# Four and three route buffers in the second and third walk of a graph kernel, with the route's lag set to 0

### Which function is being tuned?

```python
def _graph_conv(h, s, d, W, b, norm_src, norm_dst):     # layer 0, twice (conv1, conv2)
    h = h * norm_src
    m = jax.ops.segment_sum(h[s], d, num_segments=N)
    m = m * norm_dst
    return m @ W + b
...
    msgs = edge_weight[:, None] * h[edge_src]           # layer 1 (msg)
    agg = jax.ops.segment_sum(msgs, edge_dst, num_segments=N_NODES)
...
    out = jax.ops.segment_sum(h_src * attn[:, None], tgt, num_segments=num_nodes)    # layer 2 (cos), tgt is src
...
    rst = jax.ops.segment_sum(msg, dst, num_segments=N_NODES)                        # layer 3 (gat)
...
x = _layernorm(x + _L0_gnn_ref(x, src, dst, ...), axis=-1)
x = _layernorm(x + _L1_gnn_ref(x, L1_gnn_W, L1_gnn_b, edge_weight, src, dst), axis=-1)
x = _layernorm(x + _L2_gnn_ref(x, edge_index_t, L2_gnn_kernel), axis=-1)
x = _layernorm(x + _L3_gnn_ref(src, dst, x, ...), axis=-1)
```

### What does the change do?

`ROUTED` gets a fourth entry, the number of buffers of `tile_hot`, `lane_far`, `lane_hi` and `lane_lo`: 2 in conv1, 4 in conv2, 3 in msg. The further `tile_hot` buffers and all lane buffers become tensors of their own in each walk. `ROUTE_LAG` goes from 3 to 0 in conv2 and msg and stays 4 in conv1. The waits on `routed` follow the number of buffers. `block_of` takes its length from the registers, which are as many as before.

```diff
-ROUTED = {"conv1": (2, 0, True), "conv2": (8, 2 * (T - 1), False), "msg": (6, 2 * (T - 1) + 8 * T, False)}
-ROUTE_LAG = {"conv1": 4, "conv2": 3, "msg": 3}
+ROUTED = {"conv1": (2, 0, True, 2), "conv2": (8, 2 * (T - 1), False, 4), "msg": (6, 2 * (T - 1) + 8 * T, False, 3)}
+ROUTE_LAG = {"conv1": 4, "conv2": 0, "msg": 0}
...
-            per_turn, first_column, late = ROUTED[name]
+            per_turn, first_column, late, slots = ROUTED[name]
...
+            if routes:
+                tile_hots = [tile_hot[:, k, :] for k in range(2)]
+                tile_hots += [sb(f"{name}_tile_hot{k}", [P, KT], F16, scope)[:, :] for k in range(2, slots)]
+                lane_far = sb(f"{name}_lane_far", [P, slots, P], F32, scope)
+                lane_hi = sb(f"{name}_lane_hi", [P, slots, P], F16, scope)
+                lane_lo = sb(f"{name}_lane_lo", [P, slots, P], F16, scope)
...
+            def slot_free(t, c, k):
+
+                n = route_column(t, c, k)
+                return n - k if late and k < slots else n - slots + 1
...
-                if c % HU == 0:
-                    eng.load(regs, block_row[0:1, bass.ds(t * U + c, HU)])
-                return eng.snap(regs[c % HU], min_val=0, max_val=NB - 1)
+                if c % len(regs) == 0:
+                    eng.load(regs, block_row[0:1, bass.ds(t * U + c, len(regs))])
+                return eng.snap(regs[c % len(regs)], min_val=0, max_val=NB - 1)
...
-                                ins = pe.matmul(bank[RB + q][:, 0:size], lane[:, k % 2, :], tile_hot[:, k % 2, a:a + size], start=False, stop=True,
+                                ins = pe.matmul(bank[RB + q][:, 0:size], lane[:, k % slots, :], tile_hots[k % slots][:, a:a + size], start=False, stop=True,
...
-                                if late or not first or k >= 2:
-                                    if not (late and k < 2):
-                                        dve.wait_ge(routed.handle, routed.at(n - 1))
-                                    else:
-                                        dve.wait_ge(routed.handle, routed.at(route_column(t, c, 0)))
-                                dve.tensor_scalar(tile_hot[:, k % 2, :], space["tiles_h"][:, :], tile_of[:, bass.ds(first_column + n, 1)], None,
+                                if late or not first or k >= slots:
+                                    dve.wait_ge(routed.handle, routed.at(slot_free(t, c, k)))
+                                dve.tensor_scalar(tile_hots[k % slots], space["tiles_h"][:, :], tile_of[:, bass.ds(first_column + n, 1)], None,
...
-                                    if late or not first or k >= 2:
-                                        act.wait_ge(routed.handle, routed.at(n - 1 if not (late and k < 2) else route_column(t, c, 0)))
+                                    if late or not first or k >= slots:
+                                        act.wait_ge(routed.handle, routed.at(slot_free(t, c, k)))
```

More of the change, by code:

```diff
@@ L238, in edge_space @@
     take("tail", "tile_hot", KT, F16)
-    take("tail", "lane_far", 2 * P)
-    take("tail", "lane_hi", P, F16)
-    take("tail", "lane_lo", P, F16)
     take("tail", "hot_hi", RC * NB, BF16)
@@ L255, in edge_space @@
     space["hot_hi"] = space["hot_hi"].rearrange("p (g c b) -> p g c b", g=2, c=RC)
-    for name in ("lane_far", "lane_hi", "lane_lo"):
-        space[name] = space[name].rearrange("p (s l) -> p s l", s=2)
     return space
@@ L1067, in layers @@
         space[k] for k in ("tile_of", "lane_of", "code_hi", "code_lo", "hi_src", "tile_hot", "hot_hi", "place"))
-    lane_far, lane_hi, lane_lo = (space[k] for k in ("lane_far", "lane_hi", "lane_lo"))
     prefix = bank[2][:, 0:NB]
+    iota_far = bank[3][:, 0:P]
     def walk(name, key, rows, width, kind):
@@ L1390, in set_lanes @@
                                         act.sem_inc(waits_passed.handle, 1)
-                                    act.activation(lane_far[:, k % 2, :], space["lane_mid"][:, :], ACT.Abs,
+                                    act.activation(lane_far[:, k % slots, :], space["lane_mid"][:, :], ACT.Abs,
                                                    bias=lane_of[:, column]).then_inc(lane_far_set.handle, 1)
-                                    if late or not first or k >= 2:
-                                        act.wait_ge(routed.handle, routed.at(n - 1 if not (late and k < 2) else route_column(t, c, 0)))
+                                    if late or not first or k >= slots:
+                                        act.wait_ge(routed.handle, routed.at(slot_free(t, c, k)))
                                         act.sem_inc(waits_passed.handle, 1)
                                     act.wait_ge(lane_far_set.handle, lane_far_set.at(n + 1))
-                                    act.activation(lane_hi[:, k % 2, :], lane_far[:, k % 2, :], ACT.Relu, bias=code_hi[:, column],
+                                    act.activation(lane_hi[:, k % slots, :], lane_far[:, k % slots, :], ACT.Relu, bias=code_hi[:, column],
                                                    scale=-float(P << LOWBITS)).then_inc(lanes_set.handle, 1)
-                                    act.activation(lane_lo[:, k % 2, :], lane_far[:, k % 2, :], ACT.Relu, bias=code_lo[:, column],
+                                    act.activation(lane_lo[:, k % slots, :], lane_far[:, k % slots, :], ACT.Relu, bias=code_lo[:, column],
                                                    scale=-float(P)).then_inc(lanes_set.handle, 1)
```

### What did one profiled run look like?

How to read it: one execution, slowest core, us unless ns; L and a number is a source line. 1 busy time by engine, 2 the same in 40 slices (tenths; PEclk the granted TensorE clock), 3 DMA queues, 4 the chain that set the end, 5 groups by cost and what they waited for, 6 DMA issues and landing times. The chain is left out here.

```text
span 13907.9 us, 287709 instructions
## 1 busy us (share of the span) xinstructions
PE 9797.8 (70%) x54289; PEld 6373.7 (46%) x54290; DVE 8762.4 (63%) x35577; ACT 4355.2 (31%) x15647; POOL 8589.9 (62%) x8833
## 2 busy tenths in 40 slices
PE   4556666666666666667777773677777578888887
PEld 4433333343333333344444442555555356666666
DVE  5566666664444444465555556777777667777777
ACT  0011001023333333332222221333333246666653
POOL 0067777755666666627777771677777447777750
PEclk9766666669999999979999995889989668888889
DMA  0132222222222222212222221222222334444430
GB/s 21 52 83 77 76 76 77 76 76 68 64 64 64 64 64 64 64 37 53 53 53 53 53 53 29 51 54 54 54 54 54 38 89 107 108 107 108 108 83 18
DMA packets 622431, 903.90 MB, mean 65 GB/s; under 512 B 309405, under 2 KB 448957, under 8 KB 622132
## 3 DMA queue, kind: packets, MB, share of 16 engines
q0 software_dynamic: 367040, 816.32, 23.5%
q1 hardware_dynamic: 255348, 87.11, 2.5%
HBM read 845.50 MB, written 59.83 MB: 65 GB/s over the span
## 5 line engine op out<-in xcount | busy, mean ns | idle before, releaser
L1169 POOL DMA_INDIRECT conv_got<-rows_conv,conv_record x3520 | 3459.4, 983 | 1814.4 <-issue 994.3
L1371 DVE TENSOR_TENSOR sums<-sums,bank 128x128 f32 (+3 forms) x8800 | 2769.2, 315 | 1413.2 <-PE bank L1256 1131.5
L1209 PE MATMUL bank<-sums 128*128 128x512 f16 x14064 | 3375.4, 363 | 0.0
L1310 DVE TENSOR_SCALAR sums<-sums 128x1760 f16<-128x1760 f16 x1758 | 1200.4, 683 | 2216.4 <-PE bank L1209 2211.7
L1256 PE MATMUL bank<-conv_got,conv_hot 128*128 128x128 bf16 (+1 forms) x10560 | 1341.4, 244 | 1601.8 <-DVE conv_hot L1321 1143.8
L1169 POOL DMA_INDIRECT cos_got<-rows_cos,cos_record x1760 | 1667.0, 947 | 813.7 <-issue 499.9
L1169 POOL DMA_INDIRECT msg_got<-rows_msg,msg_record x1760 | 1723.9, 979 | 683.9 <-issue 524.1
L1169 POOL DMA_INDIRECT gat_got<-rows_gat,gat_record x1760 | 1677.3, 953 | 543.1 <-issue 428.9
L1256 PEld LDWEIGHTS bank<-conv_got,conv_hot 128*128 128x128 bf16 x10560 | 801.9, 105 | 2328.1 <-DVE conv_hot L1321 1397.3
L1397 ACT ACTIVATE sums<-sums 128x128 f16<-128x128 f32 x1758 | 706.3, 402 | 3535.4 <-PE bank L1209 3507.0
L1209 PEld LDWEIGHTS bank<-sums 128*128 128x128 f16 x14064 | 1275.9, 101 | 953.5 <-issue 118.5
(11 more groups left out here) (330 smaller groups left out, 15392.0 us busy)
## 6 DMA issues: line engine op xcount, KB each, us to landing
conv_got<-rows_conv,conv_record POOLq DMA_INDIRECT x3520
msg_got<-rows_msg,msg_record POOLq DMA_INDIRECT x1760
cos_got<-rows_cos,cos_record POOLq DMA_INDIRECT x1760
gat_got<-rows_gat,gat_record POOLq DMA_INDIRECT x1760
rows_gat<-gat_rows_rows SPq DMA_DIRECT2D x98, 130.0 KB, 2.1
rows_conv<-first_part SPq DMA_DIRECT2D x14, 672.0 KB, 4.4
conv_record<-records_dst SPq DMA_DIRECT2D x440, 16.0 KB
rows_cos<-cos_rows_rows SPq DMA_DIRECT2D x98, 65.0 KB, 1.9
```

Source lines behind the costliest of these rows:

```text
L1169: pool.indirect_dma_start(out=got[:, s, 0:width], out_offset=None, in_=rows, in_offset=bass.IndirectOffsetOnAxis(ap=record[s // HU][:, s % ...
L1209: ins = pe.matmul(bank[RB + q][:, 0:size], lane[:, k % 2, :], tile_hot[:, k % 2, a:a + size], start=False, stop=True, skip_group_check=True)
L1310: dve.tensor_scalar(tile_hot[:, k % 2, :], space["tiles_h"][:, :], tile_of[:, bass.ds(first_column + n, 1)], None, ALU.is_equal).then_inc( ...
L1371: dve.tensor_tensor(row, row, bank[banks[s % len(banks)]][:, 0:row.shape[-1]].unsqueeze(1), ALU.add).then_inc(added.handle, 1)
```

### How fast was the old version?

| what | before |
|---|---|
| median of 3 runs | 13925.76 us (13908.6 to 13926.77) |
| the profiled execution's own time | 13910.05 us |
| its span in the profile | 13907.9 us |
| busy TensorE (PE) | 9797.8 us, 70% |
| busy VectorE (DVE) | 8762.4 us, 63% |
| busy GpSimd (POOL) | 8589.9 us, 62% |
| busy ScalarE (ACT) | 4355.2 us, 31% |
| mean granted clock of TensorE | 0.864 |

### What happened to the run time?

The kernel now needs 2.5% less time.

The kernel takes 13568.69 us (13559.99 to 13573.74, 4 runs) where the kernel before takes 13925.15 us in the same series, 0.9746 of it, with a 95% interval of 0.9729 to 0.9763. The forecast was 13420 us with 13360 to 13530 us: the way is right, the gain of 356 us is smaller than the 505 us forecast, and the time lies 39 us above the range.

A forecast was written before the change was run, and what follows sets the result against it. The second walk was taken to become bound by GpSimd's gathers; 13926 us less 500 for that walk and 5 for the msg walk gives 13420 us, with 13360 to 13530 us 8 times in 10.

The forecast's parts named there:

- the ring: Second walk: with two buffers, VectorE and TensorE wait for each other, about 1.1 us idle per column; the change opens it.
- The next limit: Second walk: once VectorE may run ahead, GpSimd's gathers set the pace, needing 0.957 us and 0.27 us of issue each.
- the pace itself: Second walk: a gather every 1.275 us instead of 1.57 us, near the cos walk's 1.26 and the msg walk's 1.28 us.
- the term: Second walk's saving: 1760 x (1.57 - 1.275) us is 519 us, taken as 500 us.
- the 19 us that were kept back for waits on records: Second walk: of 519 us computed only 500 us were taken, as some waits for records would stay.
- The second failed step: Msg walk: already at the gathers' pace, so its third buffer brings about nothing, 0 to 20 us.
- 5 us saved: Msg walk: the amount subtracted in the sum for its third buffer, from a range of 0 to 20 us.
- The way to a slower time that was named: Second walk: TensorE stays at 1.2 GHz and binds it at some 3400 us, kernel about 14570 us; slower given 0.02.

### Why was the prediction wrong by 149 us, though the ring was read rightly?

**The main cause of the gain: the ring of the second walk.** The prediction said that TensorE and VectorE waited for each other there and that this, not any engine's work, set the pace: `tile_hot`, VectorE's f16 one-hot over 1760 columns for a column of edges, waited for TensorE's route (its products with `tile_hot`) of two columns earlier, and that route was done three slots late. That holds. The second walk's gathers spanned 2748.4 us before and 2327.1 us after, 421.3 us less, which is more than the whole gain of 356 us; VectorE's wait for routes fell from 483.6 to 0.0 us in 1000 us of the walk. Either half of the change does it: with lag 0 and two buffers the walk spanned 2247.0 us, with four buffers and a lag of 3 it spanned 2324.5 us.

**The next limit: the gathers.** It said that GpSimd's gathers would set the pace next. That holds too: within 1000 us of the second walk 229.7 of GpSimd's 230.6 us of idle time are issue.

**The step that failed: the pace itself.** The prediction took 1.275 us per gather for the second walk, between the paces of the cos and the msg walk, and 500 us for the term. The walk goes at 1.323 us and gave 421 us. The mean length of a gather was treated as GpSimd's own, and it isn't: a `tile_hot` that runs at the wrong moment lengthens it, up to 1388 ns in the second walk after, where the median is 947 ns. With `tile_hot` cut to two columns and everything else kept, the mean gather of the second walk fell from 1018 to 948 ns and the walk from 2327.1 to 2203.2 us. Before the change the ring kept it mostly at harmless moments, so the mean of 957 ns showed little of it: of its 880 starts in that walk 210 fell into long waits of GpSimd, 2.5 us and more after a gather's start, 216 came within 0.2 us after a gather's start, and 350 came 0.6 to 0.8 us after one, where the next gather took 967 ns on the mean. Two smaller slips stand beside it. Issue was read as 0.27 us per gather, but the row's 171.7 us of it leave out the gathers that waited for something else; from gather to gather GpSimd is idle for 0.30 us; this one didn't enter the sum. And the pace before, 1.57 us in 1000 us of the walk, is 1.562 us over the whole of it. So the 79 us missing of the 500 are 84 us from the pace after and 13 us from the pace before, less the 19 us that were kept back for waits on records and not needed: 0.9 us of such waits were left in 1000 us.

**The second failed step: "the msg walk is already at the gathers' pace, so its third buffer brings about nothing".** The premise held, the conclusion didn't: the walk got 75.5 us longer, from 2258.9 to 2334.4 us. Its gathers grew from 979 to 1022 ns because `tile_hot`, freed from its wait for a route (387.4 us in 1000 us before, none after), moved: 657 of its 660 starts had come within 0.5 us after a gather's start, and now 443 come 0.8 to 1.2 us after it, shortly before the next one's. With the msg walk's two buffers and lag of 3 put back alone the walk spanned 2255.4 us, and the kernel took 0.9694 of the time before instead of 0.9746. The two steps, 79 us of the 500 us and 80 us from 5 us saved to 75.5 us lost, make 159 us, the whole miss and 10 us more; other stages gave 4 us, and between the medians the gain is 6 us larger than between the spans.

**The clock.** The way to a slower time that was named, TensorE at its lower level, 1.2 GHz, didn't come: in both walks the granted clock is 1.00, which is 2.4 GHz, with TensorE busy 0.84 and 0.76 of the time.

The Trainium skill says in "SBUF — State Buffer", section "Who interferes with whom", that a VectorE instruction in a mode that uses both port pairs locks GpSimd out of the pair that they share, the later of the two being blocked for the whole instruction of the earlier, and that `tensor_scalar` can enter such a mode; the section "SBUF: two separate sides" warns that GpSimd can't write the descriptors of its DMAs meanwhile. The trace agrees that the two collide: a gather goes from 0.95 to 1.36 us when `tile_hot` starts 0.14 us before it. It doesn't bear out a block for the whole instruction, and the measurement decides: a gather of 0.95 us and a `tile_hot` of 0.68 us wholly inside it both kept their lengths. That the ports are the way by which they collide no run here shows; that `tile_hot` is what lengthens the gathers of the second and the msg walk is shown.

### What carries over to other kernels?

Before an engine's pace is taken as the next limit, ask whether its mean duration in the old schedule was free of collisions that the new one brings about; sort its instructions by what runs beside them, and look at the spread (in the msg walk before, a median gather of 945 ns beside a longest of 1254 ns was a sign) rather than at the mean alone. In this kernel's stages paced by GpSimd's gathers, a long f16 VectorE instruction had good and bad moments, and a wait off the critical path was what kept it at a good one. Where two edits each open the same ring, try each alone: here two buffers with lag 0 in the second walk, or the msg walk left as it was, were each 0.5% of the kernel's time better than the whole. No run put the two together.

### What did the runs show of the hardware?

A gather of 128 rows takes 0.945 us of GpSimd with 0.30 us to the next one, in all five walks (medians of 944 to 947 ns, with rows of 512 to 1040 bytes), as long as nothing holds it up. Its length depends on when a `tile_hot` of 0.68 us runs beside it. One that is still running when the gather starts lengthens it by part of what it runs on: by 0.13 us where it ran on for 0.27 us, by 0.41 us where it ran on for 0.54 us. In the second walk after, the 10 that had over 0.6 us left, having started less than 0.1 us ahead of the gather, cost it nothing (944 ns). In the msg walk before, one that starts up to 0.2 us after the gather's start hardly lengthens it (944 and 961 ns), and one that starts 0.3 to 0.5 us after it costs some 0.2 us (1147 and 1169 ns); in the second walk after, one that starts 0.5 to 0.7 us after it lengthens neither this gather nor the next (945 to 948 ns). The same VectorE instruction cut to 2 of 1760 columns took 0.23 us and left the second walk's gathers at 0.948 us. `tile_hot` isn't the only such instruction: in the first walk of the kernel before 139 gathers took over 1.4 us, and each ran beside a VectorE comparison of 128x784 bf16 values (0.97 us), as the one of 1.67 us at 2016.78 us beside a comparison that started at 2016.60 us; no run varied that one.
